# Six embedding tiles of three images, an earlier first routing round, and output stores in two pieces

## Chip, cores and metric

The kernel runs on one core of one Trainium2 chip. The metric is device time in microseconds (us) of one execution, the median of several runs. The kernel before took 504.53 us (3 runs, 504.33 to 504.66).

## What is computed

One layer of an early-fusion model: 16 images of 96x96 pixels are cut into 36 patches of 768 numbers each, embedded into 256 numbers, joined with a class token and 77 text tokens to 114 tokens per image, then passed through a latent attention with 16 heads and a layer of 8 experts. All of it is 32 bit. Cut to what matters here:

```python
z = _layernorm(patches, ln1_g, ln1_b)             # 16 x 36 x 768
z = einsum('bnp,pe->bne', z, W_proj) + b_proj     # 16 x 36 x 256
z = _layernorm(z, ln2_g, ln2_b)
h = concat([cls, z]) + pos_emb;  h = concat([h, txt])        # 16 x 114 x 256
h = h + attention(_layernorm(h))                  # scores, causal softmax, values per head
x = _layernorm(h)
inh = sigmoid(x @ Wr / temperature)               # 8 numbers per token
w = exp(-abs(inh - 1/e) / 0.1) * in_zone(inh)     # if all are 0: the two largest of exp(-dist / 0.3)
out = h + sum over experts of normalised w * ((silu(x @ Wg) * (x @ Wu)) @ Wd)
```

## The kernel before

It is written by hand: each engine (SP for the DMAs, POOL, ACT, DVE, PE) has its own list of instructions, in the order in which the functions are called in its block, and they meet through semaphores. An instruction that waits holds up all that stands behind it on its engine. Nothing reorders them.

**Embedding (to about 84 us).** The patches are held as `praw`, 72 rows (one pair of images) by 8 pairs by 768, and come in two DMAs of four pairs each. DVE takes mean and variance of four pairs (`moments`, L721) and computes one over the standard deviation with a chain of 12 tiny instructions (`rsqrt`, L730: add epsilon, a bit trick for the seed, three Newton steps, the offset). ACT normalises a pair (`norm`, L503) into `pn`, PE transposes it in six pieces (`patch_transposes`, L1096), DVE multiplies and adds the first layernorm's gain and bias (`patch_affine`, L760), PE multiplies with `wproj` (`embed`, L1104: six products of 256 columns, shown as 12 instructions because each 32-bit product is two), DVE adds the bias (`embedded`, L771). The second norm is done for four pairs at once (`second_norm`, L788), ACT writes `zn` (L532), POOL multiplies by the gain (`zg`, L474) and adds position and bias (`emb`, L477), and SP copies each image's 36 rows into `h` (L397). Ahead of all of that stand the attention's weights (`raw`), which PE and ACT multiply out first (L1083, L1089, L516). When the first tokens lie in `h`, DVE takes their moments (`token_moments`, L744) for images 0 to 3, and for the other twelve images later, in one go.

**Attention (about 84 to 242 us).** First images 0 and 1 go through `normalised`, `tokens_transposed`, `high_x`, `low_x`, `latents`, `high_latents`, `low_latents`, `project_qk` (four parts s), `project_v`. Then a loop over n = 0..15 does, for each image: PE `scores(n+1)`, `weighted(n-1)`, the projections of the next pair g = n // 2 + 1, `transposed_scores(n)`, `maxima_transposed(n+1)`, `weighted_transposed(n-1)`; DVE `maximum`, `maxima_out`, `divide`; ACT `weighted_out`, `exponentials(n)`. In the even iterations ACT also copies the queries (`qk_out`), normalises the tokens two pairs on (`normalised`) and converts one expert's weights (`weights_high`), and DVE's last step is `qk_out(g, 3)`, for which PE's `scores(n+2)` waits. Into this loop the start of the expert layer is woven: `third_norm(0, 4)` and `third_norm(4, 4)` at n = 6 and 10 on DVE (ahead of `maxima_out`), `x2_norm` at 7, 9, 11, 13 on ACT and DVE, `x2_transposed`, `x2_high`, `x2_low` at 8, 10, 12, 14, `route(0)` at 11, and then the first routing round, for images 0 to 3: `logits` (n = 13), `distances` (14), `in_zone` and `largest` (15), and behind the loop `largest`, `combined`, `weights_back(0)`.

**Experts (about 242 to 490 us).** 4 chunks of 4 images by 8 experts: `gate_up(n)` (24 products of 456 columns), `down(n)` (12), with ACT, DVE and POOL beside them. `weighted_up` needs `wb`, the routing weights that SP writes to memory (`weights_out`, L404) and reads back broadcast (`row_in`, L411). At the end of a chunk `results` adds into `res` (114 rows x 4 x 256), and `chunk_out` (L422) stores it with one DMA. The last `chunk_out` stands at the very end.

## Time and profile before

| what | us |
|---|---|
| median of 3 runs | 504.53 |
| the profiled execution: its time | 504.5 |
| its span in the trace | 502.4 |
| outside the span | 2.1 |
| TensorE busy (share of the span) | 432.1 (86%) |
| VectorE, ScalarE, GpSimd busy | 263.6, 185.9, 133.0 |
| TensorE busy from 0 to 80 us, four stretches of 20 us | 5.90, 14.37, 12.63, 9.88 |
| TensorE busy from 100 to 180 us, four stretches of 20 us | 19.23, 19.23, 18.57, 18.09 |

The trace has one row per instruction, or per run of equal ones: start, busy time, engine, line of the kernel, written tile <- read tiles, and in brackets for how long the engine was idle before and who ended that. The chain of waits goes back from the last instruction to what released it, and so on to the start; only what stands on it can shorten the kernel. "Granted clock" is the clock that TensorE was given, as a share of 2.4 GHz; it has two levels, 2.4 and 1.2 GHz.

### The profile page before, as it was taken

How to read it: one execution, taken by the hardware profiler on the slowest of the kernel's cores; microseconds unless marked ns; L12 is line 12 of the kernel's file. 1: busy time of each engine (PE TensorE's matmuls, PEld its weight loads, DVE VectorE, ACT ScalarE, POOL GpSimd, SP SyncE). 2: the span in 40 equal slices, each digit the busy share in tenths (PEclk: the TensorE clock that was granted, in tenths of full speed). 3: DMA queues.
4: the chain of work that ended last, by engine and by line, in shares of the span. 5: the costliest groups of instructions: out<-in, count | busy, mean ns of one | idle time of the engine just before them, and what ended most of it. 6: DMA issues, size and time to landing. Idle time of an engine off the chain costs nothing.

```text
span 502.4 us, 8991 instructions
## 1 busy us (share of the span) xinstructions
PE 432.1 (86%) x3591; PEld 366.4 (73%) x3591; DVE 263.6 (52%) x625; ACT 185.9 (37%) x308; POOL 133.0 (26%) x132
## 2 busy tenths in 40 slices
PE   1488474899999898895899999999999999999993
PEld 0255263587777676663789998899999999999982
DVE  3757637465676565557375662456634443453442
ACT  1331140445563663443247522462323232332230
POOL 3101340203303303123222323132332232232230
PEclk9879867899999998998799999999999999999998
DMA  7600020022012101020111001021021310112101
GB/s 226 186 2 1 24 65 23 1 66 64 10 57 66 31 34 65 2 65 2 43 33 38 26 21 47 22 67 28 21 54 23 74 32 25 38 35 60 37 0 38
DMA packets 12229, 22.05 MB, mean 44 GB/s; under 512 B 1803, under 2 KB 10387, under 8 KB 12060
## 3 DMA queue, kind: packets, MB, share of 16 engines
q1 hardware_dynamic: 12188, 21.48, 15.6%
q8 instruction: 28, 0.46, 0.4%
q14 instruction: 13, 0.11, 0.1%
HBM read 18.94 MB, written 1.93 MB: 42 GB/s over the span
## 4 chain that ended last, share of the span: by engine, by line
PE 73%; DVE 8%; issue 6%; ACT 5%; DMA 4%; POOL 2%; SPq 1%; POOLq 0%; DVEq 0%
PE ring L77 11%; PE ring L78 11%; PE ring L76 11%; PE ring L1180 6%; PE ring L1184 4%; PE proj_a L76 3%; PE proj_a L78 3%; PE proj_a L77 3%; DMA praw<-in_patches 3%; PE psY L1245 3%; PE trans L76 3%; PE trans L78 3%; PE trans L77 3%; DVE stats L725 2%; ACT probs L581 2%
## 5 line engine op out<-in xcount | busy, mean ns | idle before, releaser
L498 POOL TENSOR_TENSOR hf<-sg,wu 128x456 f32<-128x456 f32 x64 | 74.8, 1172 | 170.7 <-DVE wu L1014 123.4
L77 PE MATMUL ring<-x2h,expert_w_lo 128*128 128x456 f32 x256 | 95.4, 373 | 0.0
L76 PE MATMUL ring<-x2h,expert_w_hi 128*128 128x456 f32 x256 | 95.4, 373 | 0.0
L78 PE MATMUL ring<-x2l,expert_w_hi 128*128 128x456 f32 x256 | 95.3, 372 | 0.0
L1014 DVE TENSOR_TENSOR wu<-ring,wb 128x456 f32<-128x456 f32 x64 | 40.3, 632 | 92.5 <-PE ring L78 76.7
L670 ACT ACTIVATE sg<-ring 128x456 f32<-128x456 f32 x64 | 35.3, 552 | 118.4 <-PE ring L78 118.4
L1021 DVE TENSOR_TENSOR hl<-hf,hh 128x456 fp32r<-128x456 f32 x64 | 53.4, 843 | 20.7 <-ACT hh L677 19.6
L76 PEld LDWEIGHTS ring<-x2h,expert_w_hi 128*128 128x128 f32 x256 | 48.8, 190 | 5.3
L77 PEld LDWEIGHTS ring<-x2h,expert_w_lo 128*128 128x128 f32 x256 | 48.6, 190 | 5.1
L78 PEld LDWEIGHTS ring<-x2l,expert_w_hi 128*128 128x128 f32 x256 | 48.6, 190 | 4.9
L677 ACT CAST hh<-hf 128x456 fp32r<-128x456 f32 x64 | 36.3, 573 | 28.7 <-POOL hf L498 28.7
L838 DVE TENSOR_REDUCE mx<-ring 114x8 f32<-114x912 f32 x32 | 34.0, 1103 | 21.5 <-PE ring L1180 21.5
L488 POOL TENSOR_TENSOR h<-h,y 114x256 f32<-114x256 f32 x16 | 11.7, 730 | 107.5 <-DVE y L854 107.5
L1180 PEld LDWEIGHTS ring<-qk 32*114 32x114 f32 x1024 | 30.0, 183 | 12.0 <-issue 12.0
L1180 PE MATMUL ring<-qk 32*114 32x114 f32 x1024 | 35.9, 279 | 0.0
L481 POOL TENSOR_TENSOR expert_w_lo<-stage,expert_w_hi 128x1536 fp32r<-128x1536 f32 x8 | 27.6, 3455 | 26.1 <-ACT expert_w_hi L585 26.1
L581 ACT ACTIVATE probs<-ring 114x912 f32<-114x912 f32 x32 | 28.0, 929 | 11.3 <-PE ring L1231 11.3
L575 ACT COPY yT<-psY 128x456 f32<-128x456 f32 x16 | 8.6, 540 | 50.3 <-PE psY L1245 50.3
L76 PE MATMUL trans<-hh,expert_w_hi 128*128 128x456 f32 x64 | 24.4, 381 | 0.9 <-DVE hl L1021 0.9
L1184 PE MATMUL ring<-causal,ident_b 114*114 114x456 bf16 x64 | 16.8, 386 | 8.4 <-issue 4.8
L78 PE MATMUL trans<-hl,expert_w_hi 128*128 128x456 f32 x64 | 23.7, 370 | 0.0
L78 PE MATMUL proj_a<-hl,expert_w_hi 128*128 128x456 f32 x64 | 23.6, 369 | 0.0
(199 smaller groups left out, 761.5 us busy)
## 6 DMA issues: line engine op xcount, KB each, us to landing
wb<-routing_rows SPq DMA_DIRECT2D x32, 228.0 KB, 3.2
stage<-in_expert_weights SPq DMA_DIRECT2D x8, 768.0 KB, 4.3
out_tokens<-res SPq DMA_DIRECT2D x4, 456.0 KB
praw<-in_patches SPq DMA_DIRECT2D x2, 864.0 KB
h<-in_txt SPq DMA_DIRECT2D x2, 616.0 KB
raw<-in_attn_weights SPq DMA_DIRECT2D x1, 1024.0 KB, 9.5
wproj<-in_W_proj SPq DMA_DIRECT2D x1, 768.0 KB
h<-emb SPq DMA_DIRECT2D x16, 36.0 KB
```

What stands on the lines that cost most here:

```text
L76: pe.matmul(out, whi, xhi, start=first, stop=False)
L77: pe.matmul(out, wlo, xhi, start=False, stop=False)
L78: return pe.matmul(out, whi, xlo, start=False, stop=last)
L498: pool.tensor_tensor(hf[m][:, :], sg[m][:, :], wu[m][:, :], ALU.mult).then_inc(hf_ready, 1)
L581: act.activation(probs[:, 2 * a:2 * a + 2, :], pair(a), ACT.Exp).then_inc(exp_done, 1)
L670: act.activation(sg[m][:, :], ring[m][:, 0:TC], ACT.Silu).then_inc(sg_ready, 1)
L677: act.copy(hh[n % 2][:, m, :], hf[m][:, :]).then_inc(hh_ready, 1)
L838: dve.tensor_reduce(mx[:, :].rearrange("p (i x) -> p i x", x=STRIP)[:, 2 * a:2 * a + 2, 0:NB], pair(a).rearrange("p b (j k) -> p b j k", j ...
L1014: dve.tensor_tensor(wu[m][:, :], ring[m][:, 512:512 + TC], wb[n % 2][:, :], ALU.mult).then_inc(wu_ready, 1)
L1021: dve.tensor_tensor(hl[n % 2][:, m, :], hf[m][:, :], hh[n % 2][:, m, :].bitcast(F32), ALU.subtract).then_inc(hl_ready, 1)
L1180: return pe.matmul(bank(i)[0:T, j * T:(j + 1) * T], w, x, start=False, stop=(q_first and j == NB - 1), skip_group_check=True)
L1184: pe.matmul(bank(i)[0:T, 0:TC], ident_b[0:T, 0:T], mask[:, :].unsqueeze(1).to_broadcast([T, NB, T]), start=True, stop=False, skip_group_ch ...
```

## The change

It has three parts.

1. **Embedding in six tiles.** Tiles 0 to 4 hold three images (108 rows), tile 5 one (36 rows); each has its own DMA. ACT only subtracts the mean (`centred`); the gain of the first norm is multiplied into the weights once (`wg`), its bias goes through the weights once (`bias_row`, then `brow`), and the standard deviation is applied behind the product (`embedded`), so `patch_affine` and the two copies `zs` and `zT` are gone and ACT copies the transposes (`patches_out`). All products of the embedding go to one bank (`psY`). Tiles 0 to 2 run ahead of the first tokens, tiles 3 to 5 between the projections of images 0 and 1, and the second norms and copies of tiles 4 and 5 inside the loop (n = 1 to 4). The attention's weights are multiplied out between them.
2. **First routing round earlier.** Everything of it moves one pair of images ahead: `third_norm` to n = 5 and 9, `x2_norm` to 5, 7, 9, 11, `x2_*` to 6, 8, 10, 12, `route(0)` to 9, `logits` to 11, `distances` to 12, `in_zone` and `largest` to 13, `largest` to 14, `combined` to 15, and `weights_back(0)` ahead of the last `weighted`. Third norms get arrays of their own (`mv3`, `rstd3`).
3. **Stores in two pieces.** Rows 0 to 95 and rows 96 to 113 of `res` are two DMAs.

```diff
@@ SP
-            patches_in(0)
-            sp.dma_start(raw[:, :], attn_weights).then_inc(attw_in, 16)
+            patches_in(0)                # 108 rows, one tile
             sp.dma_start(column[:, :], by_column)
             sp.dma_start(wproj[:, :, :], ...)
             patches_in(1)
             sp.dma_start(rows[:, :, :]..., by_row.partition_broadcast(TW))
+            patches_in(2)
+            sp.dma_start(raw[:, :], attn_weights).then_inc(attw_in, 16)
...
             sp.wait_ge(cls_made, 1)
             sp.dma_start(h[0:1, :, :], cls[0:1, 2:3, :].to_broadcast([1, NI, C])).then_inc(cls_put, 16)
+            tokens_put(0)                # three DMAs into h for each tile
+            stage_load(0)
+            tokens_put(1)
...
-                sp.dma_start(out.rearrange("(c i) t n -> t c i n", i=4)[:, c:c + 1, :, :],
-                             res[:, :, :].unsqueeze(1)).then_inc(out_sent, 16)
+                for a, b in ((0, 96), (96, T)):
+                    sp.dma_start(out.rearrange("(c i) t n -> t c i n", i=4)[a:b, c:c + 1, :, :],
+                                 res[a:b, :, :].unsqueeze(1)).then_inc(out_sent, 16)
@@ ACT, ahead of the loop
+            centred(0)
+            patches_out(0)
+            for k in range(PT):
+                act.activation(wg[:, k, :], wproj[:, k, :], ACT.Identity, scale=column[:, k:k + 1])
+            centred(1); centred(2); patches_out(1)
...
+            embeddings_normalised(0)
+            patches_out(2)
...
+            embeddings_normalised(1)
+            embeddings_normalised(2)
             normalised(0)
+            centred(3)
+            patches_out(3)
             high_x(0)
-            embeddings_normalised(1)
+            centred(4)
+            patches_out(4)
             high_latents(0)
-            normalised(1)
+            centred(5)
             qk_out(0, 0)
+            patches_out(5)
             qk_out(0, 2)
+            embeddings_normalised(3)
             values_out(0)
+            normalised(1)
             high_x(1)
@@ ACT, in the loop
+                    if n in (2, 4):
+                        embeddings_normalised(n // 2 + 3)
...
-                if n in (7, 11):
+                if n in (5, 9):
                     act.wait_ge(ln3_ready, n // 4)
-                if n in (7, 9, 11, 13):
-                    x2_norm(n // 2 - 3)
+                if n in (5, 7, 9, 11):
+                    x2_norm(n // 2 - 2)
                 exponentials(n)
+                if n == NI - 1:
+                    weights_transposed(0)
@@ DVE, ahead of the loop
+            patch_moments(0)
+            patch_norm(0, 1)             # the chain of tiny instructions, without the offset
+            patch_moments(1); patch_moments(2)
+            step.then(dve.tensor_tensor(brow[:, :], proj_b[0:TW, 0:C], rows[:, 0, :], ALU.add))
+            embedded(0); embedding_moments(0)
+            norm_chain(Z_COL[0], Z_COL[0] + 1)
+            patch_norm(1, 2); embedded(1); embedding_moments(1)
+            dve.tensor_tensor(cls[0:1, 2, :], ...).then_inc(cls_made, 1)
+            embedded(2); embedding_moments(2)
+            tokens_in(0); token_moments(0, 3)
+            norm_chain(H_COL[0], Z_COL[2] + 1)
+            patch_moments(3); attention_weights_low(); patch_moments(4)
             low_x(0)
+            patch_moments(5)
             low_latents(0)
+            patch_norm(3, 3); embedded(3); embedding_moments(3)
...
             qk_out(0, 1)
+            tokens_in(1); token_moments(3, 6)
+            norm_chain(H_COL[3], Z_COL[3] + 1)
             qk_out(0, 3)
+            embedded(4); embedding_moments(4)
+            embedded(5); embedding_moments(5)
             low_x(1)
@@ DVE, in the loop
+                if n == 6: token_moments(12, NI)       # ahead of x2_low and maxima_out
+                if n in (5, 9): third_norm(n - 5, 4)   # ahead of maxima_out
                 if n + 1 < NI:
                     maxima_out(n + 1)
+                if n == 0: token_moments(6, 9)
+                if n == 1: norm_chain(H_COL[6], Z_COL[4] + 1)
+                if n == 2: token_moments(9, 12)
+                if n == 3: norm_chain(H_COL[9], Z_COL[5] + 1)
+                if n == 7: norm_chain(H_COL[12], NCOL)
+                if n == 12: distances(0)
+                if n == 13: in_zone(0); largest(0, 8)
+                if n == 14: largest(0, 9)
                 if n >= 1:
                     divide(n - 1)
@@ PE
+            tokens_transposed(0); patch_transposes(3)
+            latents(0)
+            embed(3); patch_transposes(4)
+            project_qk(0, 0); project_qk(0, 1)
+            embed(4); patch_transposes(5)
+            project_qk(0, 2); project_qk(0, 3)
+            embed(5)                     # waits until z of tile 4 has been read from psY
             project_v(0)
             tokens_transposed(1); latents(1); scores(0)
```

## Rows read from the trace of the kernel before

**Rows 1.** The page: granted TensorE clock in 40 slices, tenths of full speed.

```profile
PEclk9879867899999998998799999999999999999998
```

**Rows 2.** Chain of waits up to the first scores: start, length, what.

```profile
26.53 5.23 PE proj_b L1108 x12
...
35.11 2.59 PE proj_b L1108 x12
...
51.53 0.71 SPq L397
52.28 1.95 DMA h<-emb
...
84.24 1.52 PE ring L1184 x4
```

**Rows 3.** Timeline from 0 to 60 us, all engines.

```profile
8.45 3.77 DVE L725 BATCH_NORM_STATS2 stats<-praw 72x6 f32<-72x384 f32 x8 [8.45 <-DMA praw<-in_patches]
...
10.83 2.07 PE L1083 MATMUL ring<-raw 128*128 128x256 f32 x4 [10.83 <-DMA raw<-in_attn_weights]
...
17.94 3.79 ACT L506 ACTIVATE pn<-praw,offset,rstd 72x768 f32<-72x768 f32 x4
...
44.88 0.17 DVE L735 TENSOR_SCALAR newton<-mv 72x4 f32<-72x4 f32 x1
...
47.00 0.16 DVE L741 SCALAR_TENSOR_TENSOR offset<-mv,rstd 72x4 f32<-72x4 f32 x1
...
54.45 1.41 DVE L725 BATCH_NORM_STATS2 stats<-h 114x6 f32<-114x256 f32 x4 [1.95 <-DMA h<-emb]
...
58.74 1.09 ACT L506 ACTIVATE xn<-h,offset,rstd 114x256 f32<-114x256 f32 x2 [7.55 <-DVEq L815]
```

**Rows 4.** Chain of waits in the loop; L1184 x4 starts the scores of images 2, 4, 8, 10, 14.

```profile
99.41 0.95 PE ring L1184 x4
...
116.58 0.95 PE ring L1184 x4
...
151.57 0.95 PE ring L1184 x4
...
170.32 0.95 PE ring L1184 x4
...
188.29 2.56 issue
...
212.62 0.95 PE ring L1184 x4
```

**Rows 5.** Timeline of ACT from 96 to 127 us.

```profile
122.76 1.75 ACT L581 ACTIVATE probs<-ring 114x912 f32<-114x912 f32 x2 [1.35 <-PE ring L1231]
```

**Rows 6.** Timeline of DVE, from two windows between 96 and 203 us.

```profile
121.45 0.63 DVE L822 TENSOR_TENSOR xl<-trans,xh 128x456 fp32r<-128x456 f32 x1 [0.66 <-ACT xh L554]
...
146.72 0.37 DVE L865 BATCH_NORM_AGGREGATE mv<-stats 114x2 f32<-114x6 f32 x4
...
149.67 0.63 DVE L844 TENSOR_TENSOR mdiag<-trans,column 128x456 fp32r<-128x456 f32 x1 [0.21 <-DVE offset L741]
...
166.71 0.63 DVE L877 TENSOR_TENSOR x2l<-trans,x2h 128x456 fp32r<-128x456 f32 x1 [2.05 <-ACT x2h L594]
```

**Rows 7.** Chain of waits at the end of the attention.

```profile
220.53 0.59 PE ring L1184 x2
...
229.38 1.76 PE psY L1245 x32
...
231.98 1.52 DVE rt L911
...
242.21 0.38 PE ring L76
```

**Rows 8.** SP's timeline: the last store.

```profile
496.62 0.30 SPq L424 DMA_DIRECT2D out_tokens<-res  x1
```

**Rows 9.** Busy time of each engine, clock, DMA share, GB/s in a stretch of the last store.

```profile
498.00:498.50 0.50, 0.00 (x0) 0.00 (x0) 0.00 (x0) 0.00 (x0) 0.00 (x0) 1.00 0.38 106
```

550 lines of the change are left out of this document (326 added, 224 removed).

## The prediction

> **What bounds the kernel now.** I read the granted clock first, then the chain of waits from its start, then the timeline of the stretches where the chain changes engine, and last the loop. Three stretches differ.
>
> Up to the first scores at 84.24 us [rows 2] TensorE is not the bound: the chain runs through the patch DMA, the moments, the products at half clock (12 instructions in 5.23 us against 2.59 later), POOL, a DMA of 1.95 us and DVE [rows 2, 3]. Its busy time there is some 10 of each 20 us (table above). From the first scores to image 14 the loop takes 17.17 us for two images (99.41 to 116.58), 18.75 where the `x2` work joins (151.57 to 170.32), then 20.53 and 21.77; inside the third of these PE stood still for 2.56 us, to 190.85 [rows 4], and the clock has a dip behind it and another near the end of the attention [rows 1]. There the time is set by DVE: 21.7 us lie between the last scores (220.53) and the first expert product (242.21), which is 0.38 long, half speed [rows 7]. The expert layer is PE at full load, and the change leaves its instructions alone. Behind it comes the last store, issued at 496.62 [rows 8], in a span of 502.4.
>
> **Part 1, the embedding.** I follow the new lists of instructions with the old durations.
>
> - First patches. Moments could begin at 8.45, when 72 rows x 4 x 3 KB were in [rows 3]. Now 108 rows x 3 KB are enough, 0.33 MB for 0.88 MB. Bounds: no gain (8.45) and the issue plus one small DMA as in the tokens' copy (0.8 + 0.7 + 1.95 = 3.5). The data needed some 6 us for 0.88 MB, so I take 5.3.
> - Two moments at 3.77 / 8 = 0.47 each and small steps: 1.5. Centring: 3.79 / 4 = 0.95 [rows 3]. Six transposes, half clock: 1.3. That is 9.3.
> - `bias_row` stands ahead of `embed(0)`: 12 instructions of 256 columns at half clock, 5.2. The four first matmuls of the trace took 2.07, 0.52 each, no better than the 5.23 / 12 = 0.44 of the slow dozen [rows 2, 3], so PE starts at 1.2 GHz. 14.6. `wg` on ACT (six of about 0.5, from 1.09 for two [rows 3]) hides under it; without that cover it would cost 3.
> - `embed(0)` 2.6 (5.2 if the clock is still low): 17.2. Bias and scale 0.4, moments 0.7, a chain of 12 tiny steps 47.16 - 44.88 = 2.3 [rows 3]: 20.8. ACT, POOL, POOL: 0.6 + 0.7 + 1.0: 23.2.
> - SP is not free then: `cls_made` comes behind a chain without offset (2.1), `embedded(1)`, moments and the addition on DVE, at 24.5; the class copy is issued in 0.6; then three copies of 0.71 and the last one's 1.95 [rows 2]: 29.3. Here 1.9 us of the tile's lead is given back.
> - Moments of three images (1.4) and one chain: 33.2. Before, moments began at 54.45 and `xn` at 58.74 [rows 3]. So 25.5 us are won up to here.
>
> Much of that goes again, because what was hidden behind image 0 in eight pairs is now squeezed between its own projections. ACT must do two `zn`, `xn`, `centred(3)` and `patches_out(3)` before `high_x(0)`: 39.1, so 5.9 us instead of 2.3. `latents(0)` at half clock ends at 42.7. `high_latents(0)` stands behind `patches_out(4)`, thus behind `embed(3)` and the transposes on PE: 48.9, DVE's half 49.5. `embed(4)` needs tile 3's z out of the single bank: the chain of tile 3 to 5 (2.1) and `embedded(3)` give 52. DVE then has moments, memsets, a copy, three tokens' moments and another chain (58.2) before it reads tile 4's z at 59.2, and `embed(5)` waits for that on PE, with `project_v(0)` behind it: 62 at full clock, 64.5 at half. From there `project_v`, `values_out`, `xn` of images 2 and 3, transposes, `xh`, `xl`, `latents(1)` are one serial row of 7 to 8 us. First scores at 69 to 72, 70.5 taken, against 84.2: **-13.7**. With everything at half clock it is 74 (-10), with early data and full clock 67 (-17).
>
> **Part 1 in the loop.** DVE gets chains of 2.4 us at n = 1, 3, 7 and moments of 1.4 us at n = 0, 2, ahead of `divide`, and ACT two `zn` of 0.55 at n = 2, 4 on its full list. In an odd iteration DVE idles 0.66 ahead of `xl` [rows 6] and ACT 1.35 ahead of the exponentials [rows 5]; with about 1.4 of air a chain costs about 0.9; moments cost 0.6 to 0.85, since `qk_out(g, 3)` behind them releases the next scores. Sum: 0.6 (n = 0), 1.65 (1, 2), 1.0 (3, 4), 0.9 (7): +4.2. The moments of images 12 to 15 at n = 6 lie where DVE idles 2.05 us for `x2h` [rows 6] anyway: 0; without that cover 1.9.
>
> **Part 2, routing.** `third_norm` took 149.67 - 0.21 - 146.72 = 2.7 us [rows 6] at n = 6 and 10. Taken from n = 10 it frees 1.8 of the 2.56 stall (20.53 - 18.75) and about 1.6 of half clock behind it [rows 4]; from n = 6, 0.65. But at n = 5 and 9 it now stands in the same iteration as the `x2_norm` of ACT that needs it, and `exponentials` is behind that. In the frame of image 3 DVE is through `xl` at 122.05, the norm at 124.8, ACT's `x2_norm` at 125.4, where the exponentials began at 122.76 [rows 5, 6]: 2.6 late, with 1.35 of idle ahead of it on ACT but little in what follows, so +2.2 at n = 5; at n = 9 `route(0)` fills 1.3 of the hole, +0.9. The `x2` work at n = 6 is +1.6 (18.75 - 17.17 [rows 4]). `distances` at n = 12 is +0.75 like other work ahead of `qk_out`; logits leave n = 13, -0.3. Sum: -3.4 - 0.65 + 2.2 + 0.9 + 1.6 + 0.75 - 0.3 = **+1.1**.
>
> **End of the attention.** `in_zone` and `largest` (3.4 us, the first of them 1.52 [rows 7], or 2.2 without such an outlier) leave the path behind the loop and now delay `divide(12)`, and with it the maximum of image 15, by 1.6 to 2.9. Then `weighted(14)` comes at 231 to 232.3 in old time instead of 229.38 [rows 7], the transposed scores and exponentials 8 us on, `weighted`, copy, transposes another 2.3. `combined` (3.1) fits beside. First expert product at 239.9 to 241.2, against 241.9: **-1.4**. The pause of 3.5 us ahead of the expert layer becomes two of 0.6 to 1.5. If the clock then stays up, the first 12 products at 0.38 [rows 7] cost half, -2.3; I take half of this, **-1.2**. `wb` comes 6 us behind `weights_transposed` as before and is just in time.
>
> **Part 3, the store.** Between 498 and 498.5 the DMA engines are 0.38 busy [rows 9]: 6 of 16 work, and 114 rows are 6 x 19. The transfer, 76 KB for each of six, takes about 4.1 us. 96 rows on 16 engines are 24 KB each, 1.3 us; 18 rows on 9 engines 0.4; the second issue (0.30 [rows 8]) is covered by the first's flight. Gain 2.3; bounds -0.3 (memory takes no more than it took) and 2.6. **-2.3.** The three other stores are hidden.
>
> The Trainium skill says on this in "DMA: Bandwidth & Descriptors", section "Why a DMA increments its semaphore by 16 and not by 1", that the number of engines is the largest up to 16 that divides the outermost sizes. By that rule 114 gives 6, and the trace agrees with its 0.38. But its section "Rules for kernel authors" advises against two transfers to disjoint partition halves, since they serialize on the same engines. That would leave the store at its old length plus an issue, the third rival below.
>
> **The sum.** -13.7 + 4.2 + 1.1 - 1.4 - 1.2 - 2.3 = -13.3. The profiled execution took 504.5 (span 502.4 and 2.1 around it), equal to the median of 504.53 in practice, so 491.2; I say 491.
>
> **Rivals.**
> - *The embedding's one bank and shared lists cost more* (0.17). Each `embed` waits for DVE's read of the last z, and a pause of 3 us can put PE at half clock for the next dozen (+2.6 each [rows 2]). Two such dozens and slow latents put the first scores at 76 or 77: 497. For: the dip after each long pause. Against: a part of these dozens lies under DVE's chains.
> - *The inserted DVE work is hidden* (0.15). If the loop's air takes the chains and the norms, -5, and the clock stays up, -1.2: 485. For: VectorE is busy 263.6 of 502.4 us only. Against: its idle time comes in pieces as short as 0.66 [rows 6], and `qk_out(g, 3)` is last on its list.
> - *The store gains nothing* (0.06), because the two pieces share engines and follow each other: 491.2 + 2.3 + 0.3 = 494. Against: 10 of 16 engines idle [rows 9].
> - *Slower* (0.04): PE falls to half clock inside the loop. A pause of 2.56 us in one iteration was followed by a slow stretch that cost 1.6 us [rows 4]. The change puts 1 to 2 us of pause into seven iterations. If the clock stays low between them, PE's 16 us of work in each pair of images grows by about 8, and over two pairs eats the gain: from two such pairs on it is slower, at three 491 + 24 = 515. Against: from 140 to 180 us PE was busy 18.57 and 18.09 of each 20 us (table), and the clock stayed up [rows 1].
> - *It does not do what it says* would be an embedding that still waits for all tiles; the lists show that it doesn't.
>
> Main case (0.58): 485 to 496, from the bounds of the first scores (-17, -10) and of the end. With the one-bank and hidden cases within reach, the range is **484 to 498**. A measurement of this kernel can tell 0.2% (1 us) from no change. Faster 0.95, same 0.01, slower 0.04.
>
> **What would show each step.** First moments near 5.3 us; `xn` near 33; a wait of PE for z (DVE) ahead of the last `embed`; L1184 first at 70.5. In the loop, ACT idle ahead of its `x2_norm` at n = 5 and 9, and PE waiting for `probs` there; no stall of 2.6 us at n = 10. PE's idle time ahead of the first expert product below 2 us. DMA share near 1 for a microsecond in the last store. The prediction is wrong if the first scores come outside 67 to 74, if the loop from scores 2 to scores 14 (113.2 before) changes by more than 6 us, or if a clock dip appears in the loop at places where none is now.

## The result, and the profile after

| | before | after |
|---|---|---|
| median of this measurement | 504.43 us (502.44 to 504.66, 4 runs) | 498.43 us (496.73 to 499.73, 4 runs) |
| ratio | | 0.9877, interval 0.9854 to 0.9899 |
| profiled execution, its span | 504.5, 502.4 | 497.38, 495.7 |
| first moments of patches (L725; L805) | 8.45 | 4.27 |
| first scores (L1184; L1304) | 84.24 | 71.95 |
| scores of image 2 | 99.41 | 87.59 |
| scores of image 6 | 133.75 | 124.92 |
| scores of image 8 | 151.57 | 147.39 |
| scores of image 14 | 212.62 | 207.54 |
| first expert product | 241.86 | 236.71 |
| last `res`, second of two | 495.91 | 490.87 |

The kernel is 6.0 us faster; 13.5 were forecast, with 484 to 498 as the range. The measured time lies just outside it. The table has the whole story in small: 11.8 us are won up to the scores of image 2, 6.7 of them are lost again up to image 14, and the rest is the store. A second measurement of the same kernel gave 498.29 (497.42 to 500.29, 5 runs), with a profile that puts these points within 0.2 us of the same times.

**The first 72 us.** The chain of waits of the kernel after:

```profile
5.76 11.28 DMA pos<-in_pos_emb
17.14 0.43 DVE brow L873
17.60 0.50 DVE z L840
...
22.89 1.86 DVE newton L818
...
25.98 0.49 DVE z L840
26.61 4.49 PE psY L1227 x12
31.13 0.49 DVE z L840
...
32.42 1.09 DVE stats L805 x3
...
54.11 4.38 PE psY L1227 x12
...
61.72 2.75 PE psY L1227 x12
...
71.95 1.52 PE ring L1304 x4
```

The first link shown is a load of 36 KB, issued from 5.76 on, whose data released `brow` at 17.14. It is the last of the three loads of the position embedding, which stand behind the 1 MB of `raw` in SP's list and ahead of eight others. The forecast had the data for `brow` there in time. `brow` does not read the position embedding, only `rows`; it waits because the kernel counts both loads on one semaphore (`rows_in`, L872). A semaphore for `rows` alone was not tried. Then a chain of tiny VectorE steps, each 0.16 elsewhere, has one of 1.86. Then the single bank: `embed(2)` starts only when z of tile 1 is made, and after that pause its 12 products take 4.49 where the last dozen takes 2.75: the granted clock was 0.50 from 27 to 29 us. At 54.11 the same number of products takes 4.38. The moments of the first tokens stand at 32.42, and the first scores come 1.5 later than the 70.5 of the forecast.

**The long small steps.** VectorE and GpSimd, timelines of the same stretch:

```profile
21.92 0.72 POOL L518 TENSOR_TENSOR zg<-zn,rows 108x256 f32<-108x256 f32 x1 [4.07 <-ACT zn L565]
22.72 0.72 POOL L522 TENSOR_TENSOR emb<-zg,posb 108x256 f32<-108x256 f32 x1
23.41 1.26 POOL L528 TENSOR_TENSOR attw_l<-raw,attw_h 128x512 fp32r<-128x512 f32 x1
24.63 0.72 POOL L530 TENSOR_TENSOR attw_l<-raw,attw_h 128x256 fp32r<-128x256 f32 x1
```

```profile
22.02 0.64 DVE L819 SCALAR_TENSOR_TENSOR rstd<-newton,rstd 108x2 f32<-108x2 f32 x1
22.70 0.16 DVE L817 TENSOR_TENSOR newton<-rstd 108x2 f32<-108x2 f32 x1
22.89 1.85 DVE L818 SCALAR_TENSOR_TENSOR newton<-newton 108x2 f32<-108x2 f32 x1
24.77 0.59 DVE L819 SCALAR_TENSOR_TENSOR rstd<-newton,rstd 108x2 f32<-108x2 f32 x1
```

22.89 + 1.85 = 24.74: the step ends when GpSimd's L528 does (23.41 + 1.26 = 24.67). 24.77 + 0.59 = 25.36 is the end of L530 (25.35), and 22.02 + 0.64 = 22.66 that of L518 (22.64). A step of two values a row is as long as what is left of the GpSimd instruction beside it.

**The loop.** Chain of waits, the scores of images 2, 6, 8 and 14 (those of 4, 10 and 12 stand at 106.68, 166.57 and 188.72; answers to [rows 4]):

```profile
87.59 0.95 PE ring L1304 x4
...
124.92 0.95 PE ring L1304 x4
...
147.39 0.95 PE ring L1304 x4
...
207.54 0.95 PE ring L1304 x4
```

| from the scores of image | before | after | change |
|---|---|---|---|
| 2 to 4 | 17.17 | 19.09 | +1.92 |
| 4 to 6 | 17.17 | 18.24 | +1.07 |
| 6 to 8 | 17.82 | 22.47 | +4.65 |
| 8 to 10 | 18.75 | 19.18 | +0.43 |
| 10 to 12 | 20.53 | 22.15 | +1.62 |
| 12 to 14 | 21.77 | 18.82 | -2.95 |

The stretch from 6 to 8 holds image 5's end, where the third norm now stands. ACT's timeline there, then PE's:

```profile
129.21 0.54 ACT L621 CAST xh<-trans 128x456 fp32r<-128x456 f32 x1
133.18 0.60 ACT L565 ACTIVATE x2n<-h,offset,rstd 114x256 f32<-114x256 f32 x1 [3.42 <-DVEq L942]
133.68 1.73 ACT L648 ACTIVATE probs<-ring 114x912 f32<-114x912 f32 x2
```

```profile
134.64 0.59 PE L1304 MATMUL ring<-causal,ident_b 114*114 114x456 bf16 x2 [1.55 <-ACT probs L648]
135.46 0.72 PE L1304 MATMUL ring<-causal,ident_b 114*114 114x456 bf16 x2 [0.23 <-ACT probs L648]
136.11 1.90 PE L1300 MATMUL ring<-qk 32*114 32x114 f32 x32
```

ACT stands 3.42 us for VectorE's chain (130.34 to 133.08, answering to [rows 6]); before, it stood 1.35 for PE in the same place of an odd iteration [rows 5]. PE waits 1.55 for the exponentials, and its next 32 products take 1.90 us, where the same 32 take 1.07 at full clock (177.63 us). From 136.0 to 139.0 the granted clock was 0.50.

At image 9 ACT waits exactly as long:

```profile
174.82 0.60 ACT L565 ACTIVATE x2n<-h,offset,rstd 114x256 f32<-114x256 f32 x1 [3.42 <-DVEq L942]
```

There the products of `route(0)` fill 1.4 us of PE's pause (174.57 to 175.98). PE then waits only 0.31 for the exponentials, and the clock stays at 2.4 GHz. `route(0)` itself moved from image 11 to image 9, so its time now stands in the stretch from 10 to 12 and no longer in that from 12 to 14.

**The clock**, granted in 40 slices (answers to [rows 1]):

```profile
PEclk9986878999989999997799999999999999999999
```

**The end.** The chain of waits at the end of the attention, then VectorE, GpSimd and PE in three timelines (answering to [rows 7]):

```profile
227.75 2.99 DVE rt L1010
```

```profile
227.32 0.43 DVE L935 BATCH_NORM_STATS2 stats<-h 114x6 f32<-114x256 f32 x1 [0.85 <-POOL h L547]
227.66 3.06 DVE L1010 TENSOR_TENSOR rt<-rt 114x32 f32<-114x32 f32 x1
```

```profile
227.24 3.43 POOL L538 TENSOR_TENSOR expert_w_lo<-stage,expert_w_hi 128x1536 fp32r<-128x1536 f32 x1
```

```profile
236.71 0.73 PE L85 MATMUL ring<-x2h,expert_w_hi 128*128 128x456 f32 x1
237.24 0.58 PE L86 MATMUL ring<-x2h,expert_w_lo 128*128 128x456 f32 x1
```

The same pattern at a larger size: a step of 114 x 32 values, and one on the chain, ends with GpSimd's 3.43 us (227.66 + 3.06 = 230.72; 227.24 + 3.43 = 230.67). The "outlier" of 1.52 of [rows 7] fits this too: there GpSimd ran the same tile's instruction (`expert_w_lo`, L481) from 230.00 for 3.43, and the step ended at 233.5. The expert layer still begins at 1.2 GHz. From its first product it takes 254.16 us to the last `res`, before 254.05.

**The store.** Busy time, clock, DMA share and GB/s by stretches, for [rows 9]:

```profile
492.50:493.00 0.50, 0.00 (x0) 0.00 (x0) 0.00 (x0) 0.00 (x0) 0.00 (x0) 1.00 0.93 254
493.00:493.50 0.50, 0.00 (x0) 0.00 (x0) 0.00 (x0) 0.00 (x0) 0.00 (x0) 1.00 0.90 199
493.50:494.00 0.50, 0.00 (x0) 0.00 (x0) 0.00 (x0) 0.00 (x0) 0.00 (x0) 1.00 0.89 260
```

The share goes from 0.38 to 0.9, as forecast; the rate goes from 102 to 143 GB/s before to 199 to 260 GB/s. The whole transfer is in the DMA rows for about 4 us before and 2.3 us after. From the last `res` to the span's end it is 495.7 - 490.87 = 4.8 us where it was 502.4 - 495.91 = 6.5.

### The profile page after: what moved, and what is told of

It reads as the page before. It is cut to its first block, busy times and chain, and to the rows that moved or that the text cites. A ratio compares the mean times of both kernels' runs of the same rounds, so it can differ in the third digit from the quotient of the medians.

```text
span 495.7 us, 8991 instructions
## 1 busy us (share of the span) xinstructions
PE 434.4 (88%) x3567; PEld 368.4 (74%) x3567; DVE 261.0 (53%) x637; ACT 187.6 (38%) x316; POOL 129.7 (26%) x129
## 3 DMA queue, kind: packets, MB, share of 16 engines
HBM read 19.09 MB, written 1.93 MB: 42 GB/s over the span
## 4 chain that ended last, share of the span: by engine, by line
PE 72%; DVE 12%; ACT 6%; issue 5%; DMA 2%; SPq 1%; POOL 0%; POOLq 0%; DVEq 0%; ACTq 0%
PE ring L87 11%; PE ring L86 11%; PE ring L85 11%; PE ring L1300 5%; PE ring L1304 3%; PE proj_a L85 3%; PE proj_a L87 3%; PE proj_a L86 3%; PE psY L1227 3%; PE trans L85 3%; PE psY L1365 3%; PE trans L87 3%; PE trans L86 3%; DMA pos<-in_pos_emb 2%; DVE mx L914 2%
## 5 line engine op out<-in xcount | busy, mean ns | idle before, releaser
L1300 PEld LDWEIGHTS ring<-qk 32*114 32x114 f32 x1024 | 31.9, 193 | 12.1 <-issue 12.1
L1300 PE MATMUL ring<-qk 32*114 32x114 f32 x1024 | 38.0, 290 | 0.0
L1227 PE MATMUL psY<-wg,pT 128*108 128x256 f32 (+1 forms) x72 | 20.7, 448 | 7.9 <-DVE z L840 7.9
L1304 PE MATMUL ring<-causal,ident_b 114*114 114x456 bf16 x64 | 17.2, 385 | 10.2 <-issue 5.3
L1227 PEld LDWEIGHTS psY<-wg,pT 128*108 128x108 f32 (+1 forms) x72 | 14.0, 202 | 13.5 <-issue 7.6
```

What stands on the lines that cost most here:

```text
L1227: last = pe.matmul(embed_bank(t), pT[t % 2][:, k * w:(k + 1) * w], wg[:, k, :], start=(k == 0), stop=(k == PT - 1))
L1300: return pe.matmul(bank(i)[0:T, j * T:(j + 1) * T], w, x, start=False, stop=(q_first and j == NB - 1), skip_group_check=True)
L1304: pe.matmul(bank(i)[0:T, 0:TC], ident_b[0:T, 0:T], mask[:, :].unsqueeze(1).to_broadcast([T, NB, T]), start=True, stop=False, skip_group_ch ...
```

## The experiments

### The three parts, each by itself

*stores_alone*: the kernel before with the stores in two pieces, and nothing else.

```diff
-                sp.dma_start(out.rearrange("(c i) t n -> t c i n", i=4)[:, c:c + 1, :, :],
-                             res[:, :, :].unsqueeze(1)).then_inc(out_sent, 16)
+                for a, b in ((0, 96), (96, T)):
+                    sp.dma_start(out.rearrange("(c i) t n -> t c i n", i=4)[a:b, c:c + 1, :, :],
+                                 res[a:b, :, :].unsqueeze(1)).then_inc(out_sent, 16)
```

> The kernel before with only the stores cut into rows 0 to 95 and 96 to 113. Theory 1 (96 rows spread over 16 DMA engines where 114 rows use 6; the changed kernel's last store had 0.9 of the engines busy at 254 GB/s): the wait on the last store falls from 5.1 to about 2.9 us, the store costs one more issue of 0.5 us, total -1.7 us against the kernel before. Rival (two pieces that share engines only follow each other, the gain of 1.7 us in the tail came from something else): 0 to +0.3 us, and the share of busy DMA engines in the last store stays near 0.4.

Measured: 502.96 us (502.79 to 503.81, 5 runs), ratio 0.9962 (0.995 to 0.9974) to 504.75, which is -1.9 us. The share in its last transfer:

```profile
498.00:498.50 0.50, 0.00 (x0) 0.00 (x0) 0.00 (x0) 0.00 (x0) 0.00 (x0) 1.00 0.94 195
```

So the 96 rows are not held to six engines, and the two pieces together are faster than the one. Whether the 18 rows run beside or behind the 96 the shares don't tell. The gain is clear of zero; with an interval of -1.3 to -2.5 it agrees with the 1.7 expected here and does not exclude the 2.3 of the prediction.

*routing_alone*: the kernel before with the first routing round's steps moved as in the change, the embedding and the stores as they were (the three conditions on ScalarE stand for all such lines).

```diff
-                if n in (7, 11):
+                if n in (5, 9):
                     act.wait_ge(ln3_ready, n // 4)
-                if n in (7, 9, 11, 13):
-                    x2_norm(n // 2 - 3)
+                if n in (5, 7, 9, 11):
+                    x2_norm(n // 2 - 2)
```

> The kernel before with only the first routing round moved one pair of images ahead (third norm at n = 5 and 9, and all that follows). Theory 1 (the move takes a stall of 2.6 us and a slow-clock stretch away at n = 10, but puts a wait of ACT for the third norm ahead of the exponentials at n = 5 and 9, adds x2 work at n = 6 and delays the maximum of image 15): first expert product between 1 us earlier and 1 us later, total -1 to +1 us. Rival (the routing move is worth what was forecast, and the loss in the loop of the changed kernel comes from the embedding's work in it): -3 to -5 us. A wait of ACT on DVE of about 3 us ahead of its x2_norm at n = 5 and 9 is expected by theory 1.

Measured: 505.31 us (501.32 to 508.24, 12 runs), ratio 1.0012 (0.9986 to 1.0037). The move by itself gives nothing. Its runs scatter more than those of any other kernel here; the profiled one is its second fastest, so its trace shows the mechanism and not the mean. There the stretch from image 6 to 8 is 20.94 us, 3.12 more than the 17.82 before; the prediction's terms for it sum to 3.15. ACT waits 3.42 for the third norm as in the kernel after, and PE waits as long for the exponentials (1.57 here, 1.55 there), but the clock stays at 2.4 GHz:

```profile
142.81 0.59 PE L1189 MATMUL ring<-causal,ident_b 114*114 114x456 bf16 x2 [1.57 <-ACT probs L581]
...
144.15 1.07 PE L1185 MATMUL ring<-qk 32*114 32x114 f32 x32
```

So the pause straight ahead does not decide the clock: the same one is followed by 1.2 GHz in the kernel after and not here. The stretch from 10 to 12 is 22.15 in both kernels, and the step of `combined` meets GpSimd here too:

```profile
232.71 3.07 DVE L936 TENSOR_TENSOR rt<-rt 114x32 f32<-114x32 f32 x1
```

*embedding_alone*: the kernel after with the routing round and the stores put back as they were, so that the embedding alone is new (the diffs above, reversed).

> The changed kernel with the routing round put back to its old places and the stores back to one piece, so the embedding in six tiles alone. Theory 1: first scores at 72 us as in the changed kernel, 12 us earlier than before; chains and moments in the loop give back 4 to 5 us, the end of the attention is as before: total -7 us against the kernel before. Rival (the inserted work in the loop is what eats nearly all): -2 to -4 us. The three parts alone should add up to about -6 to -7 us, the change as a whole.

Measured: 499.59 us (498.84 to 503.61, 6 runs), ratio 0.9906 (0.9881 to 0.9931), which is -4.7 us. It lies between the 7 of theory 1 and the 2 to 4 of the rival. First scores at 72.94, those of image 2 at 88.59, those of image 14 at 208.32. From image 2 to 14 the loop is 6.5 us longer than before. Up to image 6 it is as in the kernel after. From 6 to 8 it takes 19.54 us (17.82 before): `token_moments(12, NI)` stands at n = 6, where `x2_low` and its idle time do not stand in this kernel, and the prediction gave 1.9 to this case. From 12 to 14 it takes 23.11 us (21.77 before): behind PE's pause of 2.57 us, to 185.21, the slow stretch is longer.

| part | forecast | measured, by the ratios |
|---|---|---|
| embedding | -13.7 + 4.2 = -9.5 | -4.7, within 1.3 |
| routing | +1.1 - 1.4 - 1.2 = -1.5 | +0.6, within 1.3 |
| stores | -2.3 | -1.9, within 0.6 |
| sum | -13.3 | -6.0; the whole change -6.2 (0.0123 x 504.4), within 1.1 |

So no term of more than about 2 us stands between the parts. The embedding alone misses by 4.8, the routing by 2.1; the stores' miss is within the noise.

### The wait of ScalarE at images 5 and 9

*exps_first*: the kernel after; at images 5 and 9 the exponentials and `high_latents` are issued ahead of the wait for the third norm.

```diff
-                if n in (5, 9):
-                    act.wait_ge(ln3_ready, n // 4)
-                if n in (5, 7, 9, 11):
+                if n in (7, 11):
                     x2_norm(n // 2 - 2)
...
                     if g + 1 < G:
                         high_latents(g + 1)
+                if n in (5, 9):
+                    act.wait_ge(ln3_ready, n // 4)
+                    x2_norm(n // 2 - 2)
```

> The changed kernel, but at n = 5 and 9 ACT does the exponentials (and the copy of the latents behind them) first and then waits for the third norm and does x2_norm. Theory 1 (the wait for the third norm holds up exponentials(5) and (9)): the scores of image 8 come 2 to 3 us earlier relative to those of image 6, those of image 12 about 1 us earlier relative to image 10; total -2 to -3.5 us against the changed kernel, so 495 to 496 us and a ratio near 0.983 to the kernel before. Rival (DVE itself is late there, since maxima_out and divide stand behind the third norm, and PE waits for y): less than 0.7 us.

Measured: 490.44 us (490.2 to 493.1, 5 runs), ratio 0.9725 (0.9707 to 0.9743): 8.0 us under the kernel after, more than either theory gave to the wait alone. ACT at image 5:

```profile
131.77 1.75 ACT L648 ACTIVATE probs<-ring 114x912 f32<-114x912 f32 x2 [1.35 <-PE ring L1352]
```

The 1.35 of idle time of [rows 5] are back. From image 6 to 8 it is 18.97 us (22.47), from 10 to 12 21.19 (22.15), from 14 to the first expert product 27.97 (29.17), and the expert layer takes 251.93 instead of 254.16. That is 3.5 + 1.0 + 1.2 + 2.2 = 7.9; as the scores of image 2 came 0.7 later in this profile, its span is 7.2 shorter. The first two terms, 4.5 us, are the waits and the clock straight behind them. The other two come later, in the last images and the expert layer, in code that was not touched, and the granted clock differs there (below).

*exps_at5*: the same edit at image 5 alone.

> The kernel after the change with the exponentials ahead of the wait for the third norm at image 5 alone; at image 9 the wait stays ahead of them. With both moved the stretch from the scores of image 6 to those of image 8 went from 22.47 to 18.97 us, and that from 10 to 12 from 22.15 to 21.19. Theory 1 (each of the two waits is paid in its own stretch, 3.5 us at image 5 and 1 at image 9, and the clock at the start of the expert layer depends on the last images' pauses): 6 to 8 takes 19.0 us, 10 to 12 takes 22.1, and the whole is 492 to 495.5 us. Theory 2 (what the kernel with both moved gained, 8 us, is mostly the clock, which falls wherever a pause is left in the loop): the wait at image 9 is followed by 1.2 GHz and the whole is 496 us or more.

Measured: 493.6 us (492.76 to 493.92, 4 runs), ratio 0.9775 (0.9762 to 0.9787). The chain:

```profile
124.56 0.95 PE ring L1307 x4
...
143.51 0.95 PE ring L1307 x4
...
162.71 0.95 PE ring L1307 x4
...
184.85 0.95 PE ring L1307 x4
```

18.95 us from 6 to 8, as with both; 22.14 from 10 to 12, as in the kernel after. So each wait is paid in its own stretch, 3.5 at image 5 and 1.0 at image 9: theory 1. The two waits are equally long (3.42 us of ACT each); the one at image 9 costs less because `route(0)` fills PE's pause there, and the one at image 5 has 1.2 GHz behind it. Its expert layer begins at half clock and takes 254.13 us, and its last images take 29.2: of the 3.2 us between this kernel and exps_first only 1.0 is the wait at image 9.

### The clock at the start of the expert layer

*warm*: the kernel after with added products on PE whose result nothing reads.

```diff
+            def keep_busy(times):
+                pe.wait_ge(v_ready, G)
+                for _ in range(times):
+                    pe.matmul(proj_b[0:T, 0:TC], ident_b[0:T, 0:T], causal[:, :].unsqueeze(1).to_broadcast([T, NB, T]),
+                              start=True, stop=True)
...
+                if n == NI - 1:
+                    keep_busy(10)
                 if n >= 1:
                     weighted(n - 1)
...
+            keep_busy(10)
             weighted(NI - 1)
+            keep_busy(3)
             weighted_transposed(NI - 1)
```

> The kernel after the change with products on TensorE whose result nothing reads: ten of 114 x 456 ahead of the second masks' values of image 14, ten ahead of image 15's and three ahead of its transpose. They add work in stretches in which TensorE waits for other engines. In the kernel after the change the granted clock is at 1.2 GHz for 3.4 us from 228.4 and for 6.8 us from 235.2, in which the first expert products run; the kernel with the exponentials first has full clock there, its expert layer (first product to last sum of residues) took 251.3 us against 253.6. Theory 1 (the expert layer's first products pay for the idle time ahead of them by the clock): the stretch from 235 runs at 2.4 GHz, the expert layer takes 251 to 252 us, and the whole is 495.5 to 497.5 us, if the added products delay nothing. Theory 2 (the clock at the start of the expert layer falls whatever PE does in the last images, or the added products delay what they cover by as much): 498 to 500 us.

Measured: 499.11 us (498.12 to 501.11, 6 runs), ratio 0.9893 (0.9873 to 0.9912): no gain. But the trace separates two things:

```profile
239.71 0.45 PE L85 MATMUL ring<-x2h,expert_w_hi 128*128 128x456 f32 x1
240.00 0.37 PE L86 MATMUL ring<-x2h,expert_w_lo 128*128 128x456 f32 x1
```

The first products run at 2.4 GHz, and the layer takes 251.91 us, 2.25 less than the 254.16 of the kernel after. The added products themselves delayed the first one from 236.71 to 239.71. So the price of a start at 1.2 GHz is 2.2 us in these kernels (1.5 in embedding_alone, whose clock came back earlier); filling the pauses, in this form, costs more than that.

| kernel | scores 14 to first expert product | first product | expert layer |
|---|---|---|---|
| after | 29.17 | 0.73 us | 254.16 |
| after_again | 29.42 | 0.73 us | 253.99 |
| tokens_first | 29.59 | 0.73 us | 253.88 |
| exps_at5 | 29.21 | 0.73 us | 254.13 |
| exps_first | 27.97 | 0.46 us | 251.93 |
| wl_early | 27.95 | 0.46 us | 251.91 |
| all_together | 27.96 | 0.45 us | 251.92 |
| best | 26.75 | 0.46 us | 251.92 |
| best_front | 26.67 | 0.45 us | 251.93 |
| routing_alone | 27.51 | 0.45 us | 251.94 |
| embedding_alone | 29.08 | 0.73 us | 253.43 |
| stores_alone | 29.21 | 0.73 us | 254.09 |
| before | 29.24 | 0.73 us | 254.05 |

In these kernels, none of which has added products, the two go together: 28 us or less and a start at 2.4 GHz (0.46 us), over 29 and one at 1.2 (0.73). Which causes which, a common cause apart, the runs don't settle. The last pauses of PE do not decide it: ahead of the first product routing_alone has 1.54, 0.45 and 0.65 us of them and starts at 2.4 GHz, the kernel after has 1.56, 0.44 and 0.65 and starts at 1.2. What differs is earlier: in the kernel after the clock had already been at 1.2 GHz from 221.2 to 224.2 us and from 228 to 231, in routing_alone only from about 232 to 235. Each line of the table is one profiled execution. The mean granted clock differs between executions of one kernel too (0.955 to 0.964 in exps_first), so the 1.2 and 2.2 us need not be in all of them.

### GpSimd beside VectorE

*wl_early*: the kernel after; `weights_low(7)` on GpSimd goes from image 14 to image 13.

```diff
-                if n % 2 == 0:
+                if n % 2 == 0 and n < 14:
                     weights_low(n // 2)
+                if n == 13:
+                    weights_low(7)
```

> The kernel after the change with one GpSimd instruction moved: the residue of the last expert's weights (3.43 us), issued in image 14 in the kernel after the change, goes ahead of image 13's addition. In the kernel after the change a VectorE step of 114 x 128 elements of the routing took 3.06 us at 227.66 while that GpSimd instruction ran from 227.24 to 230.67, and VectorE's combined(0) is what the transpose of the routing weights waits for. Theory 1 (VectorE and GpSimd exclude each other while a GpSimd tensor_tensor runs, on the path at the end of attention): the VectorE step takes under 1 us, the first expert product starts 1.5 to 2.5 us before the 236.7 of the kernel after the change, and the whole is 496 to 497 us. Theory 2 (the step is long beside the path; another wait is as late): the step is short, and the first expert product starts within 0.7 us of where it did, the whole 498 to 499. If the same delay turns up at another instruction of image 13 instead, the sum is the same as by theory 2.

Measured: 495.55 us (494.16 to 499.25, 6 runs), ratio 0.9824 (0.9795 to 0.9853), 2.9 us under the kernel after. The same step and GpSimd's instruction, from two timelines:

```profile
228.92 0.18 DVE L1012 TENSOR_TENSOR rt<-rt 114x32 f32<-114x32 f32 x1
```

```profile
221.47 3.44 POOL L538 TENSOR_TENSOR expert_w_lo<-stage,expert_w_hi 128x1536 fp32r<-128x1536 f32 x1 [2.38 <-ACT expert_w_hi L654]
```

(The expectation calls the step one of 114 x 128 elements; it has 114 x 32.) 3.06 became 0.18 with nothing changed but when GpSimd runs. The trace gives 1.2 for the last images and 2.2 for the start at full clock; its scores of image 2 came 1.0 later than in the kernel after. So the first product stands at 236.48, only 0.2 earlier, where theory 1 had 1.5 to 2.5, and neither theory has it all.

The part that holds the step can be read by itself, from image 14's `y` on VectorE to the first expert product. With the long step it takes 10.66 in the kernel after and 10.14 in both exps_first and routing_alone. With the short one it takes 9.17 in wl_early, 9.10 in best and 9.01 in best_front. Only all_together has the short step and 10.15: its PE is at 1.2 GHz from 216 to 226 us. So the step is worth about 1 us where the clock is up, and can be hidden by a slow PE where it is not. That moving GpSimd's instruction gains 2.9 us in all is measured; 2.2 of it are the clock of the expert layer in that one trace.

The Trainium skill has a rule for this, in "SBUF — State Buffer", section "Who interferes with whom": a VectorE instruction with two SBUF inputs contends with a GpSimd instruction that reads SBUF, and contention there is an exclusive lock. The rows agree: `stats<-h`, with one input, is not lengthened at 227.32 (0.43) while GpSimd begins; the next, with two, is.

### The front

*tokens_first*: the kernel after; the class token's sum ahead of the norms of tiles 1 and 2, and a bank of its own for `embed(1)`.

```diff
-            return psY[0:width(t), 0:C]
+            return (proj_b if t == 1 else psY)[0:width(t), 0:C]
...
             dve.sem_inc(ln2_ready, 1)
+            dve.wait_ge(cls_in, 16)
+            dve.tensor_tensor(cls[0:1, 2, :], cls[0:1, 0, :], cls[0:1, 1, :], ALU.add).then_inc(cls_made, 1)
             patch_norm(1, 2)
             embedded(1)
             embedding_moments(1)
-            dve.wait_ge(cls_in, 16)
-            dve.tensor_tensor(cls[0:1, 2, :], cls[0:1, 0, :], cls[0:1, 1, :], ALU.add).then_inc(cls_made, 1)
...
-                after(pe, z_ready, t)
+                after(pe, z_ready, 1 if t == 2 else t)
```

> The kernel after the change, with two edits ahead of the first scores. The sum for the class token is put ahead of the reciprocal standard deviations of patch tiles 1 and 2 on VectorE, and embed(1) writes proj_b, so that embed(2) no longer waits for the evacuation of embed(1). In the kernel after the change z of tile 1 is read at 25.98 us, the products of embed(2) begin at 26.61 and take 4.48 us at 1.2 GHz, z of tile 2 is read at 31.13, and the moments of the first three images of tokens begin at 32.42; PE waits 4.70 us for z there. Theory 1 (the one bank of the embeddings and the late class token hold the front of the kernel): embed(2) ends by about 25, the moments of the tokens begin at 27.5 to 28.5, the first scores start 3 to 4.5 us before the 71.95 of the kernel after the change, and the whole is 494 to 496 us. Theory 2 (what is late next in the front is the attention's own chain, with the weights' residues and the order of the engines, so that an earlier first image waits there): the moments begin early, the first scores move by less than 1 us, and the whole stays at 497 to 499.

Measured: 494.53 us (492.71 to 495.79, 4 runs), ratio 0.9796 (0.9771 to 0.982), 3.9 us under the kernel after, as theory 1 had it for the whole. Its moments come 0.5 later than it said, and its first scores moved by 2.6 instead of 3 to 4.5. The moments of the tokens:

```profile
28.97 1.08 DVE L805 BATCH_NORM_STATS2 stats<-h 114x6 f32<-114x256 f32 x3 [0.76 <-DMA h<-emb]
```

28.97 for 32.42, and what it waits for is no longer the bank but the copy of the tokens. The scores of image 2 come at 82.72, 4.9 earlier. The first scores are at 69.37, at full clock, for 71.95 at half, so from here on I read the front at image 2.

*all_together*: exps_first, tokens_first and wl_early in one, and the three loads of the position embedding ahead of patch tile 2.

```diff
+            for i in range(TILE):
+                sp.dma_start(pos[i * NPATCH:(i + 1) * NPATCH, :], pos_emb[0, 1:, :]).then_inc(rows_in, 16)
             patches_in(2)
             sp.dma_start(raw[:, :], attn_weights).then_inc(attw_in, 16)
-            for i in range(TILE):
-                sp.dma_start(pos[i * NPATCH:(i + 1) * NPATCH, :], pos_emb[0, 1:, :]).then_inc(rows_in, 16)
```

> The kernel after the change with the exponentials of images 5 and 9 ahead of ScalarE's wait for the third norm, the class token and the bank of embed(1) as in tokens_first, the last expert's weight residue on GpSimd ahead of image 13's addition, and the three loads of the position embedding ahead of patch tile 2 and the raw attention weights (VectorE waited 2.34 us for them, until 17.14). Theory 1 (the terms add up): 490.4 of the kernel with the exponentials first, less 3 to 4.5 for the class token and bank, less 1.5 to 2 for the residue, less 1 for the position embedding: 482.5 to 485.5 us, first scores at 66 to 68. Theory 2 (each of these waits covers the next one): first scores at 70 to 72, the whole 488 to 490.5 us.

Measured: 487.35 us (485.4 to 490.97, 6 runs), ratio 0.967 (0.9635 to 0.9704), between the theories: the terms do not add up. exps_first, tokens_first and wl_early gained 8.0, 3.9 and 2.9 us, 14.8 in all, and together they gain 11.1 here and 12.0 in best. The traces say why: exps_first and wl_early each hold the same 2.2 us of the expert layer's start, which can be won only once. The bias row's wait is gone, and another is there: the tokens' copy landed at 31.02.

```profile
31.02 1.08 DVE L808 BATCH_NORM_STATS2 stats<-h 114x6 f32<-114x256 f32 x3 [2.71 <-DMA h<-emb]
```

*best*: the same without that move of the loads.

> The kernel that put all the changes together (487.35 us), with the three loads of the position embedding put back behind the raw attention weights, as after the change. With them ahead, the copy of tile 0's tokens, issued at 23.18 to 25.5, landed at 31.02, where in tokens_first, issued at 23.09, it landed at 28.97. Theory 1 (in this stretch the DMA queues are the bound, so that a load put ahead only puts another one behind): the moments of the tokens begin at 28.5 to 29.5, the first scores and all behind them come 2 us earlier, 484.8 to 486 us. Theory 2 (the later landing was chance): 487 to 488.5 us, with the moments anywhere from 29 to 31.

Measured: 486.45 us (485.62 to 487.45, 4 runs), ratio 0.9636 (0.962 to 0.9653). Token moments at 29.76, scores of image 2 at 84.95 (85.92). It is 0.45 over the range of theory 1 and below that of theory 2. The two kernels' runs overlap, so 0.9 us is not shown; that moving the loads ahead gains nothing is. The two kernels differ in nothing but the order of these loads, and yet from the scores of image 14 to the first expert product one takes 27.96, with 1.2 GHz from 216 to 226 us, and the other 26.75, with 1.2 GHz from 219 to 221.5. A difference of 1.2 us there can come without any edit there. It is 18.3 us under the kernel before, and 12.0 under the kernel after.

*best_front*: best, with tiles 4 and 5 loaded behind the tokens' copy and GpSimd's two residues held until z of tile 2.

```diff
-            for t in range(3, NTILE):
-                patches_in(t)
+            patches_in(3)
...
             tokens_put(0)
+            patches_in(4)
+            patches_in(5)
             stage_load(0)
...
             embeddings(0)
+            pool.wait_ge(z_ready, 3)
             pool.wait_ge(pads_set, 3)
```

> The kernel best, with two more edits ahead of the first scores: the loads of patch tiles 4 and 5 are issued behind the copy of tile 0's tokens (before, ahead of it), and GpSimd computes its two residues of the attention weights only when z of tile 2 is made. In tokens_first a VectorE step of 108 x 2 elements took 1.86 us, another 0.70 and another 0.59, while GpSimd ran these residues and tile 0's tokens (23.02 for 1.26 us, 24.24 for 0.73, 21.53 for 0.73). Theory 1 (GpSimd's tensor_tensor keeps VectorE's instructions with two SBUF inputs waiting, and the loads of tiles 4 and 5 keep the tokens' copy waiting): the step of 1.86 us takes 0.16, z of tile 1 is made by 24 to 24.5, the tokens' moments begin at 26.5 to 28, and the whole is 0.8 to 2.5 us shorter than best. Theory 2 (the copy lands when it did, since it is the rest of the queue that holds it): the step is short, but the moments begin within 0.4 us of those of best, and the whole is within 0.6 us of best. A third way is that tiles 4 and 5 come too late for their moments and the gain is given back there: longer than best.

Measured: 485.91 us (483.8 to 487.96, 6 runs), ratio 0.9632 (0.9607 to 0.9656): within 0.6 us of best, theory 2. No VectorE step of 1.86 is left between 20 and 30 us; the lengthened ones beside tile 0's tokens are still there:

```profile
23.25 0.70 DVE L822 TENSOR_TENSOR newton<-rstd 108x2 f32<-108x2 f32 x1
...
24.18 0.57 DVE L824 SCALAR_TENSOR_TENSOR rstd<-newton,rstd 108x2 f32<-108x2 f32 x1
...
29.28 1.08 DVE L810 BATCH_NORM_STATS2 stats<-h 114x6 f32<-114x256 f32 x3 [0.61 <-DMA h<-emb]
```

So the copy is what the moments wait for, and they begin 0.5 us earlier than in best, near the 0.4 of theory 2. Which transfers hold the copy was not separated.

*after_again*: the kernel after, unchanged, beside the last three.

> The kernel after the change, once more, beside the others. Both theories: 497 to 499.5 us; the profile shows how far the start of the scores and the stretches of 1.2 GHz move from one execution to another. Theory 1 of the expert layer (its first products pay for the pauses ahead of them) has it start below full clock again, at 236 to 237 us; by the rival, that this is chance, it may as well start at full clock.

Measured: 498.29 us (497.42 to 500.29, 5 runs), ratio 0.9876 (0.9858 to 0.9893). Its expert layer begins at 236.91 with 0.73 us, cold again, and its scores of image 2 stand at 87.50. Kernels with an unchanged front (exps_first, wl_early, warm, exps_at5) had them from 87.20 to 88.56, so a milestone of one profile is good to about 1 us.

## Why the prediction was wrong

The forecast was 491 us in a range up to 498, and it took 498.4. The waits and their order were mostly the right ones; five terms of the sum were too small in cost or too large in gain. The step that failed most in one stretch is the wait of ScalarE for the third norm at n = 5: it was priced at +2.2 with nothing for TensorE's clock, and it cost 3.5.

| term | forecast | measured |
|---|---|---|
| first scores | -13.7 | -12.3 |
| loop, image 2 to 14 and what lies ahead of image 2 | +5.3 | +7.2 |
| end of the attention | -1.4 | -0.1 |
| start of the expert layer | -1.2 | +0.1 |
| last store | -2.3 | -1.7 |
| sum | -13.3 | -6.8 |

All figures are from one profile of each kernel. The loop's figure is (207.54 - 71.95) - (212.62 - 84.24); the end's is 29.17 - 29.24; the store's is 4.8 - 6.5. The forecast's +5.3 is its +4.2 and +1.1.

- **First scores.** Right in mechanism and 1.5 us off. The forecast's steps up to `xn` said 33.2 and it was 37.5: the load of `pos` was not on the forecast's list of what `brow` waits for, small steps stood beside GpSimd, and `embed(2)` paid the half clock. That loss was then partly made up, since the later rows had been put too late. tokens_first shows 4.9 us in the single bank and the late class token together, which the forecast had named as its first rival (0.17) but priced as two slow dozens.
- **Part 1 in the loop.** Right as far as it can be read by itself. Up to image 6 it forecast +3.25 (0.6, 1.65, 1.0), and the trace has 0.47 + 1.92 + 1.07 = 3.5, with 0.47 from the first scores to those of image 2 (15.64 for 15.17). From image 8 to 10 it gave 0.9 for the chain at n = 7, and 0.43 was measured.
- **The third norm at n = 5: the step that failed most.** Forecast: -0.65, +2.2 and +1.6 from image 6 to 8, that is +3.15; measured +4.65, and exps_first takes 3.5 of it back by not letting the exponentials wait. The step read: "2.6 late, with 1.35 of idle ahead of it on ACT but little in what follows, so +2.2". The lateness was right: ACT was free at 129.75, with the old 1.35 of idle time it would have begun at 131.1, and it began at 133.68. What was missing is the clock: PE's wait for the exponentials was followed by 1.90 us for products that take 1.07. routing_alone bears it out: with the same waits and no slow stretch behind them the three terms came to +3.12. The forecast used that effect for a gain at n = 10 ("about 1.6 of half clock behind it") and not for a loss here, though its rival "Slower" named it. Why the clock fell here and not in routing_alone is open.
- **n = 9 and n = 10.** +0.9 forecast at n = 9, 1.0 shown by exps_first against exps_at5. The stall of 2.56 us at n = 10 went, as forecast. The gain came in the stretch 12 to 14 (-2.95) and not from 10 to 12 (+1.62): sum -1.3 for both, where the working gave -3.4 + 0.9 + 0.75 = -1.75. `route(0)` went from the second stretch to the first, which the working does not say. That it fills PE's pause at n = 9 was foreseen (1.3; 1.4 in the trace).
- **End of the attention.** Nothing for -1.4. The forecast took `combined` to "fit beside" with 3.1 us, and had called the first step's 1.52 an outlier. Read with GpSimd's row beside it, that number says that the cost depends on what GpSimd does, and the change moved this step to the start of GpSimd's 3.43 us. That is about 1 us (wl_early), and it is not all: routing_alone has the long step too and takes 27.51, 1.7 less than before, with one stretch at 1.2 GHz in its last images where the kernel after has three. In the kernel after, 32 products take 1.90 at 221.16, for 1.07 in routing_alone. So the -1.4 went to the long step and to stretches at 1.2 GHz, and their shares in that kernel are not separated.
- **Start of the expert layer.** Half of 2.3 had been taken. The 2.3 is right (2.2 in exps_first, wl_early and warm), and the pauses became shorter as forecast (1.56, 0.44 and 0.65 us for one of 3.54), yet the clock was at 1.2 GHz. Halving an effect that is there or not gives a value that seldom comes.
- **The store.** The engines' share went as forecast (0.93), but the two pieces took about 2.3 us and not 1.3 + 0.4: the share was 0.9 and not 1, it ran out over the last half microsecond, and the 467 KB took 27.1 us of busy engines (share times 16 times time, summed) where they had taken 24.5. The third rival, which had 0.06, is refuted by stores_alone. The Trainium skill's advice behind that rival does not reach this case: in "DMA: Bandwidth & Descriptors", section "Rules for kernel authors", its reason is that both transfers use all 16 engines, and here the one transfer used six.
- **The range.** It was drawn from the bounds of the first scores and of the end, with the loop and the rest held at their values. Five terms that each err by 0.6 to 2 us in the same direction add to 6.5. Each of them was read off the lists of instructions, with no wait that the list doesn't show.

What was said to be a sign of error: the loop from image 2 to 14 changed by 6.75 us (119.95 for 113.2), over the 6 given as the limit, and a new clock dip stands in it at 136 us. Both came.

## What to carry to other kernels

When a wait is moved on an in-order engine, look at what is queued behind it, and put that ahead of the wait if it doesn't need it: here two exponentials ahead of an `x2_norm`, at two images, were worth 8 us, more than the whole change; 4.5 of them stand where the waits were. A small VectorE instruction that is many times its usual length may be no outlier; look at GpSimd's timeline at its end. A gain that comes through the clock may show up under several edits, and is won once: don't add it twice. And a sum of many small terms, each read off an order of work without waits, leans to the fast side: widen the range towards slower.

## What was not expected of the hardware

- VectorE steps of a few values with two SBUF inputs took 3.06, 1.85 and 0.6 us in place of 0.16 to 0.19 beside a GpSimd tensor_tensor, and ended with it each time; moved apart, 0.18.
- Two waits of ScalarE, 3.42 us each, cost 3.5 and 1.0 us in their own stretches: behind the first TensorE paused for 1.55 us and ran at 1.2 GHz, behind the second it paused for 0.31 and did not. In another kernel (routing_alone) a pause of 1.57 in the same place was not followed by 1.2 GHz.
- In the profiles of all kernels here the expert layer takes 253.4 to 254.2 us where its first product takes 0.73 (seven profiles), and 251.9 where it takes 0.45 or 0.46 (seven).
- A DMA of 36 KB landed 11.3 us after its issue, with the DMA engines 0.97 busy from 7 to 12 us and 0.74 from 12 to 17. With the three such loads put ahead, another small copy, issued at 23.1 us in both kernels, landed 2 us later (31.02 for 28.97). That it is the queue is argued from this, not shown.
- 16 engines at 0.9 share wrote the output at 199 to 260 GB/s, where a share of 0.38 wrote 102 to 143. Per microsecond of busy engine it was 17 GB/s for 19: a little less than before.
